# Mamba pipeline: the next piece's small TensorE products issued one slot later

### What is the reference?

```python
def mamba_block(x, Wi, cw, cb, Wx, Wdt, bdt, Alog, Dp, Wo):   # per layer, 4 layers
    xs, z = split(x @ Wi.T)                    # 256 channels each
    u = silu(causal_conv(xs, cw, 4 taps) + cb)
    dt, Bc, Cc = split(u @ Wx.T, [8, 8 + 16])
    dt = softplus(dt @ Wdt.T + bdt)
    A = -exp(Alog)
    # for each of 512 steps in turn, 256 channels x 16 states:
    #   h = exp(dt * A) * h + dt * B * u ;  y = sum over states of h * C
    y = (y + u * Dp) * silu(z)
    return y @ Wo.T

for l in range(4):
    x = x + mamba_block(layer_norm(x), ...)
```

### Which lines change?

In TensorE's program of the Mamba stage the small products move to other places. B and C products (`by_state`) go from slots 2, 3 to 3, 4; dt products (`dt_of`) from 4, 5 to 5, 6; `add_before` from 6 to 7; both halves of `out` from 7 to 8. The second z product goes from slot 15 to the end of slot 0 of the following piece's slots, and the first from 14 to 15. The second half of the convolution, spread over slots 12 to 14 on both sides of the spreading products before, is made two taps at a time at the end of slots 13 and 14. The other engines' programs and all waits are as they were.

```diff
                 for g, task, at in steps:
                     late, k = task + 2, task + 1
-                    if late < NK:
-                        if at in (11, 12):
-                            convolve(late, 0, 2 * at - 21)
-                        if at in (13, 14):
-                            convolve(late, 1, 2 * at - 25)
+                    if late < NK and at in (11, 12):
+                        convolve(late, 0, 2 * at - 21)
                     if at == 2 and 0 <= k < NK:
                         rows(k, 1)
-                    if at == 7 and 1 <= task <= NK:
+                    if at == 8 and 1 <= task <= NK:
                         out(task - 1, (0, 1))
 
                     if 0 <= g + 1 < NK * NP:
...
                             turn(late)
                         if at in (10, 11):
                             convolve(late, 0, 2 * at - 20)
-                        if at in (12, 13):
-                            convolve(late, 1, 2 * at - 24)
-                        if at in (14, 15):
-                            project_z(late, at - 14)
+                        if at in (13, 14):
+                            convolve(late, 1, 2 * at - 26)
+                            convolve(late, 1, 2 * at - 25)
+                        if at == 15:
+                            project_z(late, 0)
                     if 0 <= k < NK:
+                        if at == 0:
+                            project_z(k, 1)
                         if at == 1:
                             rows(k, 0)
-                        if at in (2, 3):
-                            by_state(k, at - 2)
-                        if at in (4, 5):
-                            dt_of(k, at - 4)
+                        if at in (3, 4):
+                            by_state(k, at - 3)
+                        if at in (5, 6):
+                            dt_of(k, at - 5)
                     if 1 <= task <= NK:
-                        if at == 6:
+                        if at == 7:
                             add_before(task - 1)
-                        if at == 7:
+                        if at == 8:
                             out(task - 1, (2, 3))
```

### Where does the old version spend its time?

How to read it: one execution, slowest core, us unless ns; L and a number is a source line. 1 busy time by engine, 2 the same in 40 slices (tenths; PEclk the granted TensorE clock), 3 DMA queues, 4 the chain that set the end, 5 groups by cost and what they waited for, 6 DMA issues and landing times. The chain is left out here.

```text
span 3970.6 us, 47098 instructions
## 1 busy us (share of the span) xinstructions
PE 3222.8 (81%) x17496; PEld 1605.0 (40%) x17496; DVE 2468.2 (62%) x3663; ACT 1488.0 (37%) x2258; POOL 1007.4 (25%) x593
## 2 busy tenths in 40 slices
PE   5788888788867799779798689798689798688797
PEld 1222222222225566444345345345345245245245
DVE  1888888888875533555655555655554764645764
ACT  3444444444423333231533222443222443223442
POOL 1666656666640000020400030400020400110300
PEclk7788888898877799889678799678799678799678
DMA  1000000000000100200000200000200000200000
GB/s 50 0 1 1 12 1 12 1 1 1 1 2 3 37 18 18 95 1 1 9 1 1 92 1 1 9 1 1 92 1 1 8 1 1 92 1 1 9 1 3
DMA packets 24804, 57.71 MB, mean 15 GB/s; under 512 B 8925, under 2 KB 14527, under 8 KB 22540
## 3 DMA queue, kind: packets, MB, share of 16 engines
q1 hardware_dynamic: 24588, 54.84, 3.9%
HBM read 50.63 MB, written 1.05 MB: 13 GB/s over the span
## 5 line engine op out<-in xcount | busy, mean ns | idle before, releaser
L238 POOL TENSOR_TENSOR mamba_states<-mamba_states,mamba_c_of_state 128x1024 f32<-128x1024 f32 x256 | 601.8, 2355 | 396.1 <-DVE mamba_states L203 396.1
L203 DVE TENSOR_TENSOR_SCAN mamba_states<-mamba_da,bank 128x1024 f32<-128x1024 f32 x256 | 584.7, 2284 | 7.9
L285 ACT ACTIVATE mamba_da<-bank 128x1022 f32<-128x1022 f32 x256 | 261.6, 1022 | 574.6 <-PE bank L392 448.1
L380 PE MATMUL bank<-mamba_dtu,mamba_selectors 32*128 32x512 f32 x1024 | 377.7, 741 | 56.0 <-DVE mamba_states L203 56.0
L165 DVE TENSOR_TENSOR bank<-bank,mamba_b_of_state 128x1024 f32<-128x1024 f32 x256 | 311.8, 1218 | 155.0 <-PE bank L380 153.8
L392 PE MATMUL bank<-mamba_dt,mamba_a_of_state 32*128 32x512 f32 x1024 | 379.1, 737 | 4.0 <-ACT mamba_da L285 4.0
L804 POOL MEMSET x3context_t_three_times<- 128x9 f32 x4 | 0.4, 107 | 783.3 <-POOLq L2309 587.5
L380 PEld LDWEIGHTS bank<-mamba_dtu,mamba_selectors 32*128 32x128 f32 x1024 | 101.9, 207 | 216.7 <-DVE mamba_states L203 112.7
L2253 DVE SCALAR_TENSOR_TENSOR sa_exp<-bank,sa_exp 128x1024 f32<-128x1024 f32 (+3 forms) x128 | 105.2, 822 | 128.4 <-PE bank L1942 128.4
L2245 DVE TENSOR_SCALAR sa_won<-bank 128x1024 f16<-128x1024 f32 x128 | 153.7, 1219 | 48.5 <-PE bank L1882 48.5
L1568 DVE TENSOR_TENSOR lt_decayed<-bank,lt_decay 128x1024 f32<-128x1024 f32 (+3 forms) x128 | 104.9, 824 | 114.4 <-PE bank L1502 114.4
(11 more groups left out here) (474 smaller groups left out, 6626.0 us busy)
## 6 DMA issues: line engine op xcount, KB each, us to landing
lt_decay<-in_lt_decay SPq DMA_DIRECT2D x4, 4096.0 KB, 16.6
gm_w<-in_gm_w SPq DMA_DIRECT2D x8, 1024.0 KB, 5.8
moe_w<-in_moe_w SPq DMA_DIRECT2D x18, 256.0 KB, 2.8
lt_wq<-in_lt_wq SPq DMA_DIRECT2D x4, 1024.0 KB, 18.6
mamba_w_x_and_taps<-in_mamba_taps SPq DMA_DIRECT2D x4, 640.0 KB, 3.9
lt_rope<-in_lt_rope SPq DMA_DIRECT2D x4, 512.0 KB, 17.7
lt_wo<-in_lt_wo SPq DMA_DIRECT2D x4, 512.0 KB, 20.5
mamba_w<-in_mamba_w SPq DMA_DIRECT2D x4, 404.0 KB, 4.3
```

Source lines behind the costliest of these rows:

```text
L203: v.tensor_tensor_scan(hs[:, g % RH, :, :].rearrange("p f s -> p (f s)"), dA[:, g % RD, :, :].rearrange("p f s -> p (f s)"), psU(g).rearra ...
L238: p.tensor_tensor(h, h, Cn[:, task % 2, None, :].broadcast_to([P, 2, S]), ALU.mult).then_inc(s["m_hc"], 1)
L285: a.activation(dA[:, i % RD, :, 1:S], psA[:, :, 1:S], ACT.Exp).then_inc(s["m_da"], 1)
L380: ins = t.matmul(psU(i)[:, j, :], sU[rows, q, :], dtu[rows, k % 2, f, :], start=True, stop=True)
```

### What were the times without the change?

| what | value |
|---|---|
| time, median of 3 runs (lowest to highest) | 3976.02 us (3967.7 to 3979.97) |
| the profiled execution's own time / its span | 3972.38 us / 3970.6 us |
| busy over the span: PE, DVE, ACT, POOL | 3222.8, 2468.2, 1488.0, 1007.4 us |
| first to last start of the product with B (L165), 256 in all | 84.5 to 1154.7 us |
| busy in 610 to 690 us: PE, DVE, ACT, POOL | 68.47, 70.06, 35.67, 51.57 us of 80 |

### Faster or slower?

Change in run time: -2.9%.

| | before | after |
|---|---|---|
| time, median of 4 runs (lowest to highest) | 3976.9 us (3967.7 to 3979.97) | 3861.4 us (3850.42 to 3866.23) |
| the profiled execution's own time / its span | 3972.38 / 3970.6 us | 3859.92 / 3858.1 us |
| busy: PE, DVE, ACT, POOL | 3222.8, 2468.2, 1488.0, 1007.4 us | 3160.9, 2467.2, 1495.3, 1008.2 us |
| first and last start of L165 | 84.5, 1154.7 us | 80.8, 1038.9 us |

The ratio is 0.9711, 95% interval 0.9694 to 0.9728: 115.5 us less. VectorE's busy time is the same (2467.2 us); its idle time shrank.

The account below looks back on a forecast made before the run. VectorE was taken to bound the Mamba pipeline, with a 1.23 us product and 2.29 us scan per slot. Waits of 9.2 less 2, about 7 us, times 15 pieces save 105 us: 3871 us, range 3848 to 3912.

Parts of the forecast that it names:

- The main cause: Mamba slots: PE stands at next piece's small product, whose input ScalarE copies after the same slot's exponential; VectorE waited 123.4 us.
- What is removed: VectorE's waits for the spreading product: 1.41, 1.27, 3.12 and 3.38 us in the piece shown, 9.2 us together.
- One cause: All four waits come from PE's stops (2.46 us for copied B, 2.29 us for dt ReLU); slow products should go too.
- the slow products: PE products after the idle stretches: dt product at 1.22 us against 0.66 us for the B product; should go with the stops.
- What comes back: New waits from the later z product and the second dt product ahead of the normalisation: 1 to 2.5 us per piece.
- the second z product: Moves behind slot 0's gathering, about 1 us later, and delays SiLU, for which PE already waited 1.73 us.
- the normalisation: Second dt product feeds ScalarE in the slot ahead of it, which may hold VectorE some tenths.
- The sum: Waits per piece: 9.2 less 2 is about 7 us, times 15 pieces with a successor, 105 us.
- The strongest way to slower: Late SiLU and doubled convolution steps: new 10 us stop per piece replaces 9.2 us; 3991 us; chance of over 0.3% slower 0.03.

### Why was the prediction right?

The main cause is the one predicted. TensorE's in-order queue stood at small products of the next piece whose input ScalarE copied only behind an exponential that itself needed TensorE's latest spreading product. VectorE waited 121.9 us for spreading products in slots 4 to 8 (the values of `at`) before, and none there after. That it is the stop, not where the products stand, was shown by leaving TensorE's order as before and letting ScalarE copy first: 3890.15 us against 3976.9 us before, with those waits down to 9.3 us.

- **What is removed.** The prediction read 9.2 us of waits from one piece and used it 15 times. Slots 4 to 8 gave 121.9 / 15 = 8.1 us, between 6.3 and 9.9 us in single pieces; with slots 0, 1 and 14 (6.2 us before) it is 8.5 us. One piece was a little too large a sample.
- **"One cause".** The prediction said that the stops and the slow products behind them would go together, and gave the slow products no price of their own. With zero-weight products put into the two longest stops of the kernel before, TensorE's granted clock stayed at 1.00 (2.4 GHz) in slots 4 to 8, where it had fallen to 0.50, and the stage (first to last start of VectorE's product with B) shortened by 56.7 us, with the small products released as late as before; the change shortened it by 112 us. So about half of the gain comes with the clock alone, and the waits of slots 7 and 8 (3.12 and 3.38 us in the piece read), which fell from 90.9 to 24.2 us, were mostly it.
- **What comes back.** It left 1 to 2.5 us of new waits a piece. Measured: VectorE's wait for rstd, which ScalarE makes for the layer normalisation, rose by 16.3 us, the busy time of the 128x4 product behind it by 8.9 us, the wait of slot 3 by 2.2 us, together 27.4 / 15 = 1.8 us. The total was right and its shares were not: the second z product, expected about 1 us later and to delay SiLU, cost at most the 0.15 us of slot 3 (TensorE's wait for SiLU was 1.66 us against 1.73 us), and the normalisation, sized at some tenths, cost 1.7 us. Part of that, the longer 128x4 product, was not in the forecast at all. That the total fits is luck.
- **The sum.** 7 us a piece times 15, 105 us, against 112 us of stage (7.5 us a piece) and 3.8 us by which the first slot starts earlier; 3871 us forecast, 3861.4 us measured. The earlier start was not in the forecast. It seems to come with the z and convolution moves: the three kernels that have them start at 78.8 to 80.9 us, the five others at 83.1 to 87.0 us. VectorE's waits and its 128x4 product, added up by slot, went from 140.1 to 39.6 us and cover 100.5 of the 112 us. The remaining 11 us carry no bracket. Instructions follow each other closer where no wait lies between them (in the piece shown after, a product starts at 694.34 us, 0.09 us before the scan in front of it ends); that this makes up all of it is not shown.
- **The strongest way to slower**, a new stop of 10 us a piece from the late SiLU and the doubled convolution steps, did not come: with the z and convolution moves alone the kernel took 3966.17 us and its stage was 9.4 us shorter.

### What carries over to other kernels?

In an in-order queue shared by a fast cycle and side work, put a side product where its input is already there by construction, one step behind the instruction that feeds it; here its length mattered less than the wait in front of it. Filling two stops of about 2 us a piece on TensorE, without releasing it any sooner, gave back half of what removing them gave, through the clock behind them, so look at the granted clock of the stretch after the stop before pricing it from the wait alone. And sum the idle time and the busy time of every instruction in the slot: moving add_before and the output products alone took 30.1 us out of one wait and gave 24.1 us back in the length of a 128x4 instruction next to it (3975.03 us, no faster than before).

### What did the hardware show that was not expected?

VectorE's product of 128x4 elements with two SBUF operands, mean and rstd, takes 0.16 us alone. While GpSimd ran its 128x1024 sum of two SBUF operands it took up to 2.31 us with add_before and the output products moved alone. From about 60 us on it took over 0.85 us 94 times in the eight kernels measured, and each time it ended within 0.03 us of the end of a GpSimd instruction on 128x1024 elements: 57 times that sum, 37 times the product of the states with C, which also reads two SBUF operands. The Trainium skill, page "SBUF — State Buffer", section "SBUF: two separate sides", says that a VectorE instruction with two SBUF inputs and a GpSimd instruction share one port pair, held for the whole instruction by whoever starts first. The traces agree. VectorE's product with B, which has an operand in PSUM, stayed at 1.20 to 1.23 us throughout.

More work made the kernel faster: four zero-weight products a piece, 3.8 us of TensorE time, shortened each piece by about 3.8 us (56.7 / 15) with the granted clock kept at 1.00 in slots 4 to 8.
